# A fused attention and FFN kernel: each FFN window moved one iteration later, with x2 kept in DRAM

## The edit

Attention of tile i is now put together with window i-2. Two attention tiles run alone at the start and three windows alone at the end. To make room for this, and since windows now read rows of `x2` that are two tiles old, `x2` is stored to DRAM (`x2d`) after it is computed and read back in halves into one buffer `xrl` of 512 KB before the output addition. `xqw` gets a third slot. `hpre` goes from five slots to four, `accP` and `accN` from 512 columns to 256 (so that the maximum and minimum are taken in pieces of 256), `accF` and `s2row` go and use `accP` and a row of `tad`, and small constants share tiles. The waits follow the new distances.

```diff
-        x2 = sb("x2", [128, 5 * 1024], F32)
+        x2 = sb("x2", [128, 2 * 2048], F32)
+        xrl = sb("xrl", [128, 1024], F32)
-        xqw = sb("xqw", [128, 2 * 8 * 258], BF16)
+        xqw = sb("xqw", [128, 3 * 8 * 258], BF16)
-        hpre = sb("hpre", [128, 5 * 258], BF16)
+        hpre = sb("hpre", [128, 4 * 258], BF16)
-        accP = sb("accP", [128, 512], BF16)
-        accN = sb("accN", [128, 512], BF16)
-        accF = sb("accF", [128, 256], BF16)
-        s2row = sb("s2row", [1, 256], F32)
+        accP = sb("accP", [128, 256], BF16)
+        accN = sb("accN", [128, 256], BF16)
...
@@ attn_gen: x2
-                if i > 1:
-                    q.wait("v", "gp", P_out[i - 2][1 - s])
+                if i > 1 and s == 0:
+                    q.wait("v", spn, SP_cnt[i - 2])
...
+                q.wait("sy", "dv", P_x2[i][s])
+                q.wait("sy", spn, SP_cnt[i - 2] if i > 1 else 0)
+                SP_cnt[i] = q.op("sy", lambda e, S, s=s, i=i: e.dma_start(
+                    out=x2d[i * TT + 128 * s:i * TT + 128 * (s + 1), :],
+                    in_=x2s(i, s)), sem=spn, k=16)
...
@@ attn_gen: xqw
-                if s == 0 and i > 0:
-                    q.wait("a", "pe", PE_w1[i - 1][31])
+                if s == 0 and i > 1:
+                    q.wait("a", "pe", PE_w1[i - 2][31])
                 if s == 0:
-                    dst = xqv[:, par, :, 129:257]
+                    dst = xqv[:, i % 3, :, 129:257]
                 else:
-                    dst = xqv[:, 1 - par, :, 1:129]
+                    dst = xqv[:, (i + 1) % 3, :, 1:129]
...
@@ win_gen
             emit_z8b(f - 1)
+            if f >= 1:
+                pv = P_out[f - 1][1] if f - 1 < ntr else P_out[f - 1][0]
+                q.wait("sy", "gp", pv)
+            q.wait("sy", "rl", RL_cnt[f - 1])
+            if have_a:
+                q.wait("sy", "sp%d" % ((f - 1) % 2), SP_cnt[f - 1])
+                RL_cnt[f] = q.op("sy", lambda e, S, f=f: e.dma_start(
+                    out=xrl[:, :],
+                    in_=x2d[(f - 1) * TT + 128:(f - 1) * TT + 256, :]),
+                    sem="rl", k=16)
...
-                if c >= 5:
-                    q.wait("a", "dv", V_cv[f][c - 5])
+                if c >= 4:
+                    q.wait("a", "dv", V_cv[f][c - 4])
                 A_evh[f][c] = q.op("a", lambda e, S, c=c, off=off: e.activation(
-                    hpre[:, 258 * (c % 5):258 * (c % 5 + 1)], pE[:, off:off + 258],
+                    hpre[:, 258 * (c % 4):258 * (c % 4 + 1)], pE[:, off:off + 258],
                     AF.Identity), sem="ac")
...
-                        for hh in (0, 512):
-                            gsl = h4[:, 256 * (cp - 3) + hh:256 * (cp - 3) + hh + 512]
+                        for hh in range(4):
+                            gsl = h4[:, 256 * (cp - 3 + hh):256 * (cp - 2 + hh)]
...
-            q.op("v", lambda e, S: e.tensor_tensor(
-                accP[:, 0:256], accP[:, 0:256], accP[:, 256:512], OP.max))
-            q.op("v", lambda e, S: e.tensor_tensor(
-                accN[:, 0:256], accN[:, 0:256], accN[:, 256:512], OP.min))
-            q.drain("v")
...
@@ emit_z8b
             for s in subs:
+                if s == 1 and have_b:
+                    if have_a:
+                        q.wait("sy", "gp", P_out[f][0])
+                    q.wait("sy", "rl", RL_cnt[f])
+                    q.wait("sy", "sp%d" % (f % 2), SP_cnt[f])
+                    RL_cnt[f] = q.op("sy", lambda e, S, f=f: e.dma_start(
+                        out=xrl[:, :],
+                        in_=x2d[f * TT:f * TT + 128, :]), sem="rl", k=16)
+                q.wait("g", "rl", RL_cnt[f])
+                q.drain("g")
                 dst = stgF[:, 1024 * s:1024 * (s + 1)]
-                x2src = x2s(f - 1, 1) if s == 0 else x2s(f, 0)
-                P_out[f][s] = q.op("g", lambda e, S, dst=dst, x2src=x2src:
-                                   e.tensor_tensor(dst, x2src, dst, OP.add),
+                P_out[f][s] = q.op("g", lambda e, S, dst=dst:
+                                   e.tensor_tensor(dst, xrl[:, :], dst, OP.add),
                                    sem="gp")
...
         for i in range(ntr):
-            if i > 0:
-                run_interleaved(attn_gen(i), win_gen(i - 1))
+            if i > 1:
+                run_interleaved(attn_gen(i), win_gen(i - 2))
             else:
-                for _ in attn_gen(0):
+                for _ in attn_gen(i):
                     pass
         if ntr > 0:
-            for _ in win_gen(ntr - 1):
-                pass
-            for _ in win_gen(ntr):
-                pass
+            for f in range(max(0, ntr - 2), ntr + 1):
+                for _ in win_gen(f):
+                    pass
             emit_z8b(ntr)
```

More of the change, by code:

```diff
@@ L38, in __init__ @@
                                    "swi", "gd", "gp", "pe", "dv", "ac",
-                                   "ad", "vd")}
+                                   "ad", "vd", "sp0", "sp1", "rl")}
     def do(self, qn, f):
@@ L75, in build_program @@
     w2s = nc.dram_tensor("w2s", [128, 32 * D], BF16, kind="Internal").ap()
+    x2d = nc.dram_tensor("x2d", [T_TOK, D], F32, kind="Internal").ap()
     q = Q()
@@ L95, in build_program @@
         wcons = sb("wcons", [128, 4], F32)
-        wtot = sb("wtot", [1, 4], F32)
         stgA = sb("stgA", [128, 1024], F32)
@@ L112, in build_program @@
         h4 = sb("h4", [128, 32 * 256], BF16)
-        hpre = sb("hpre", [128, 5 * 258], BF16)
+        hpre = sb("hpre", [128, 4 * 258], BF16)
         k2i = sb("k2i", [128, 2 * 512], I32)
         bc2 = sb("bc2", [128, 256], BF16)
-        accP = sb("accP", [128, 512], BF16)
-        accN = sb("accN", [128, 512], BF16)
-        accF = sb("accF", [128, 256], BF16)
-        s2row = sb("s2row", [1, 256], F32)
+        accP = sb("accP", [128, 256], BF16)
+        accN = sb("accN", [128, 256], BF16)
         w2sb = sb("w2sb", [128, 2048], BF16)
         stt = sb("stt", [128, STT_COLS], F32)
[L122 to L128, removed]
+        wtot = stt.ap()[0:1, C["MX"]:C["MX"] + 4]
+        seedib = sb("seedib", [128, 4], I32)
+        seedi = seedib.ap()[:, 0:2]
+        seedp = seedib.ap()[:, 2:4]
+        consts = sb("consts", [128, 4], F32)
+        rcc = consts.ap()[:, 0:1]
+        rccn = consts.ap()[:, 1:2]
+        onec = consts.ap()[:, 2:3]
+        halfc = consts.ap()[:, 3:4]
         pB = ps_("pB", [128, 512], F32)
@@ L136, in build_program @@
         for s in ("sm", "sx0", "sx1", "so", "sw0", "sw1", "swi", "gd", "gp",
-                  "pe", "dv", "ac", "ad", "vd"):
+                  "pe", "dv", "ac", "ad", "vd", "sp0", "sp1", "rl"):
             sems[s] = st_.enter_context(nc.semaphore(s))
@@ L142, in build_program @@
         pCv = pC.ap().rearrange("p (c w) -> p c w", c=8)
-        xqv = xqw.ap().rearrange("p (b c w) -> p b c w", b=2, c=8)
+        xqv = xqw.ap().rearrange("p (b c w) -> p b c w", b=3, c=8)
         def sc(col, s=0, n=1):
             return stt[:, C[col] + s:C[col] + s + n]
-        def x2slot(i, s):
-            return (i % 2) if s == 0 else 2 + (i % 3)
         def x2s(i, s):
-            slot = x2slot(i, s)
-            return x2[:, 1024 * slot:1024 * (slot + 1)]
+            off = 2048 * (i % 2) + 1024 * s
+            return x2[:, off:off + 1024]
         def x2sh(i, s, h):
-            slot = x2slot(i, s)
-            return x2[:, 1024 * slot + 512 * h:1024 * slot + 512 * (h + 1)]
+            off = 2048 * (i % 2) + 1024 * s + 512 * h
+            return x2[:, off:off + 512]
         q.do("g", lambda e, S: e.memset(ones[:, :], 1.0))
[L160 to L164, removed]
+        q.do("g", lambda e, S: e.memset(rcc, RC))
+        q.do("g", lambda e, S: e.memset(rccn, -RC))
+        q.do("g", lambda e, S: e.memset(onec, 1.0))
+        q.do("g", lambda e, S: e.memset(halfc, 0.5))
         q.drain("g")
@@ L345, in build_program @@
                 scale=wcons[:, ctx.scale_col:ctx.scale_col + 1],
-                bias=rcc[:, 0:1]), sem="ac")
+                bias=rcc), sem="ac")
             ctx.gate[p % 2] = ("ac", a_an)
@@ L474, in build_program @@
         PE_w2, V_bc2, A_ffevD, A_ffevE, V_chF = Z(), Z(), Z(), Z(), Z()
-        P_out, SO_cnt = Z2(), Z()
+        P_out, SO_cnt, SP_cnt, RL_cnt = Z2(), Z(), Z(), Z()
         def emit_ln1_prep(i, wait_dv=0):
@@ L537, in attn_gen @@
             q.wait("t", "ac", A_evT1[i])
-            if i > 1:
-                q.wait("t", "dv", V_bc2[i - 2])
+            if i > 2:
+                q.wait("t", "dv", V_bc2[i - 3])
             for n in range(2):
@@ L588, in attn_gen @@
                 tad[:, 0:512], tad[:, 0:512], AF.Identity,
-                scale=halfc[:, 0:1], bias=halfc[:, 0:1]),
+                scale=halfc, bias=halfc),
                 sem="ac")
@@ L639, in attn_gen @@
                 if s == 1:
-                    if i >= 3:
-                        q.wait("t", "ac", A_ffevD[i - 2])
+                    if i >= 4:
```

(70 more changed lines are left out.)

## What the kernel has to compute

```python
# x: (8, 4096, 1024) float32
def attn(x):                     # gated linear recurrence, state 256
    u = x @ W_in.T
    gates = silu(x @ W_sel_in.T) @ W_sel_out.T
    a_raw, b_raw, c_raw, d_raw = split(gates, 4)
    a, b, c, dg = sigmoid(a_raw), tanh(b_raw), tanh(c_raw), sigmoid(d_raw)
    h_t = a_t * h_prev + b_t * u_t          # scan over time
    return (c * h + d_param * dg * u) @ W_out.T

def ffn(x):                      # quantized activations and weights, hidden 4096
    h = bit_linear(x, w1)                   # 1024 -> 4096
    h = depthwise_conv1d(h, conv_w, conv_b) # 3 taps over time, padding 1
    return bit_linear(silu(h), w2)          # 4096 -> 1024

x = x + layernorm(attn(layernorm(x)))
x = x + layernorm(ffn(layernorm(x)))
```

## Where the time went without the edit

| what | value |
|---|---|
| time, median of 3 runs | 3377.27 us (3374.13 to 3395.11) |
| the profiled execution | 3377.7 us |
| its span on the slowest core (others from 3351.6) | 3376.1 us |
| TensorE, matmul, busy | 1633.8 us, 48% |
| VectorE busy | 1501.6 us, 44% |
| ScalarE busy | 1197.2 us, 35% |
| GpSimd busy | 537.8 us, 16% |
| mean granted TensorE clock, share of full speed | 0.761 |
| read from and written to HBM | 232.85 and 25.17 MB |
| chain that ended last | DVE 26%, DMA 22%, PE 16%, DVEq 11%, ACT 10%, issue 9% |
| chain, attention of tile 0 alone: from L611 to the end of the last transposes, L807 | 430.06 to 493.46 us |
| chain, a boundary: end of the last W2 matmul (L1057), start of the first W1 matmul (L871) | 1332.03 and 1348.86 us |
| chain, the boundary: last transposes of the next tile (L522) | 1347.85 to 1348.86 us |
| chain, attention matmuls between W1 blocks, L542 and L550 | 1.75 and 3.49 us |

### Profiler output for the unedited kernel

One profiled execution on the slowest core, in us unless ns is written; L12 is line 12 of the kernel. 1 busy time (PEld: TensorE's weight loads), 2 busy tenths in 40 slices (PEclk: granted clock), 3 DMA queues, 4 the chain that ended last, 5 costly groups with the idle time before them and its releaser, 6 DMA issues.

```text
span 3376.1 us, 34855 instructions; the slowest of 8 cores (3351.6 to 3376.1 us)
## 1 busy us (share of the span) xinstructions
PE 1633.8 (48%) x8414; PEld 862.8 (26%) x8464; DVE 1501.6 (44%) x4764; ACT 1197.2 (35%) x1929; POOL 537.8 (16%) x817
## 2 busy tenths in 40 slices
PE   0000125455555465556565555555656564655553
PEld 0000013232323141414141414141414141413130
DVE  1024327272717171717272727263636354545161
ACT  2444434242424342424242434242433333323121
POOL 0000011212121211111112121212020202020202
PEclk9999957576868776867776867686768686768675
DMA  6777401313121313030303030303030312121303
GB/s 201 222 214 219 140 19 29 90 32 92 28 81 38 88 35 90 29 97 23 103 20 106 20 106 20 106 19 103 23 97 29 91 35 75 38 79 34 85 28 100
DMA packets 112694, 260.29 MB, mean 77 GB/s; under 512 B 12656, under 2 KB 12656, under 8 KB 112496
## 3 DMA queue, kind: packets, MB, share of 16 engines
q1 hardware_dynamic: 93200, 196.19, 20.0%
q10 hardware_dynamic: 13824, 41.95, 4.2%
q0 software_dynamic: 5472, 19.93, 2.1%
HBM read 232.85 MB, written 25.17 MB: 76 GB/s over the span
## 4 chain that ended last, share of the span: by engine, by line
DVE 26%; DMA 22%; PE 16%; DVEq 11%; ACT 10%; issue 9%; POOL 4%; ACTq 2%; POOLq 1%; SPq 0%
DMA w2sb<-w2s 14%; DVEq L58 11%; PE pD L1057 5%; DVE h L906 5%; PE pE L1057 4%; DVE h L914 4%; DVE h L898 3%; PE pE L871 3%; POOL h L1041 3%; DMA tad<-w2T 3%; DVE accP L933 2%; DMA tbc<-w2T 2%; DMA w2s<-selh 1%; POOLq L58 1%; ACTq L58 1%
## 5 line engine op out<-in xcount | busy, mean ns | idle before, releaser
L1057 PE MATMUL pD<-w2sb,h 128*128 128x512 bf16 x1006 | 437.1, 528 | 537.6 <-DMA w2sb<-w2s 357.1
L871 PE MATMUL pE<-xqw,w1t 128*128 128x258 bf16 x4352 | 561.6, 291 | 143.6 <-ACT hpre L880 139.8
L871 PEld LDWEIGHTS pE<-xqw,w1t 128*128 128x128 bf16 x4352 | 447.4, 104 | 252.3 <-issue 165.1
L1057 PE MATMUL pE<-w2sb,h 128*128 128x512 bf16 x1008 | 447.7, 538 | 46.9 <-DMA w2sb<-w2s 27.2
L826 DVE COPY xqw<-xqw 128x8 bf16<-128x8 bf16 x16 | 3.0, 187 | 830.7 <-ACT xqw L819 830.7
L880 ACT ACTIVATE hpre<-pE 128x258 bf16<-128x258 f32 x544 | 184.9, 386 | 510.8 <-DVE h L914 441.7
L1041 POOL TENSOR_SCALAR h<-k2i,onec,rccn 128x512 bf16<-128x512 int32 x272 | 266.7, 989 | 611.3 <-ACT k2i L1037 611.3
L1037 ACT ACTIVATE k2i<-h,rcc 128x512 int32<-128x512 bf16 x272 | 192.9, 720 | 359.2 <-DVE h L1026 262.4
L1057 PEld LDWEIGHTS pD<-w2sb,h 128*128 128x128 bf16 x1024 | 73.8, 103 | 886.8 <-issue 886.6
L898 DVE TENSOR_SCALAR h<-hpre,cwt,cbt 128x256 bf16<-128x256 bf16 x544 | 186.4, 407 | 116.3 <-ACT hpre L880 103.4
L819 ACT ACTIVATE xqw<-pC 128x1024 bf16<-128x1024 f32 x32 | 33.3, 1039 | 563.6 <-PE pC L807 563.6
(11 more groups left out here) (184 smaller groups left out, 2150.7 us busy)
## 6 DMA issues: line engine op xcount, KB each, us to landing
w2sb<-w2s SPq DMA_DIRECT2D x544, 256.0 KB, 2.7
tad<-w2T ACTq DMA_DIRECT2D x32, 512.0 KB, 5.2
xin<-x SPq DMA_DIRECT2D x16, 1024.0 KB, 5.3
tbc<-w2T ACTq DMA_DIRECT2D x32, 512.0 KB, 4.3
stgF<-w1T POOLq DMA_DIRECT2D x32, 512.0 KB, 4.7
stgF<-w1T SPq DMA_DIRECT2D x32, 512.0 KB, 4.8
out<-stgF SPq DMA_DIRECT2D x32, 512.0 KB, 2.9
w2s<-stgb ACTq DMA_DIRECT2D x16, 256.0 KB, 4.9
```

The source lines that it names most:

```text
L871: lambda e, S, c=c, k=k, off=off, pf=pf: e.matmul(pE[:, off:off + 258], w1t[:, 4096 * k + 128 * c:4096 * k + 128 * (c + 1)], xqv[:, pf, k, :],
L1057: coff=coff: e.matmul(bank[:, 512 * jj:512 * (jj + 1)], h4[:, 256 * c + 128 * s:256 * c + 128 * (s + 1)], w2sb[:, coff:coff + 512], start= ...
```

## Timing with the edit

Change in run time: +5.9%.

The changed kernel takes 3577.46 us (median of 10 runs, 3574.79 to 3587.89), the kernel before beside it 3375.25 us (10 runs). The ratio is 1.0594, with a 95% interval of 1.0576 to 1.0613: 5.9% slower, 200 us. The profiled execution has a span of 3573.4 us against 3376.1, which is 197 us more.

A forecast was written before the change was run, and what follows sets the result against it. VectorE was taken to pace the first FFN matmul stage and W2 transfers the second. Terms of 62 + 70 + 45 + 15 = 192 us on 3377 led to a forecast of 3560 us, range 3475 to 3625.

The forecast's parts named there:

- No gain from the later window: Boundary between attention and window: the extra iteration removes only the halo-column wait, which does not end last; gain of nothing.
- The way to the other side: Early halo lets W1 matmuls start in the 16 us after the last W2 matmul; about 220 us returned, some 3350 us.
- The ends: Start and end of the loop: one overlapped iteration fewer, one attention tile and one window run alone; about +62 us.
- The pieces of 256: Maximum and minimum in the first FFN stage: 0.6 us more per group, +4 us in each of 17 windows, +70.
- Four hpre slots: W1 stage: a group's fourth block is multiplied only after the convolution, mostly hidden; +3 us a window, about +45.
- The x2 traffic: W2 stage: 2 MB a tile delays a W2 transfer or two; +1 us each iteration, +15.

## Afterwards

### Why the prediction was right, and which terms were off

The forecast was 3560 us in a range of 3475 to 3625 (its terms add up to 192 us, which on 3377 is 3569), and the kernel took 3577 against 3375: 5.9% slower. The main cause is the room in SBUF that was taken from the first FFN stage of every window: `hpre` with four slots instead of five, and the running maximum and minimum in pieces of 256 columns instead of 512. With both undone and all else of the change left in, the ratio to the kernel before fell from 1.059 to 1.015, and the first stage of an iteration went back from 88.2 to 79.8 us (79.9 before). The rest of the loss is the un-overlapped work at the two ends. (The kernels with parts of the change were timed on a second chip, on which the kernel before took 3343 us; ratios are to the kernel before on the same chip, and their intervals are 0.5 to 0.9 per cent to either side. The changed kernel itself was not timed there.)

Point by point:

- **No gain from the later window: right.** I argued that the wait for the halo columns does not end last, because each engine keeps its order of work. In the changed kernel the first W1 matmul of the window again starts when the last transposes of the next tile end (1652.11 us in the chain; they ran 1651.10 to 1652.11). With attention of tile i put together with window i-1 again and all else as changed, the first stage stayed at 88.2 us and the kernel took 3471.1 us, a ratio of 1.038 instead of 1.059. The way to the other side that I named, a W1 stage that starts in the 16 us between the last W2 matmul and the first W1 matmul, did not happen.
- **The ends (one overlapped iteration fewer, one attention tile and one window alone), +62 us: right.** By the marks of the two traces a lone attention tile is 79.5 us, a lone window 155.5, and the iteration that goes is 171.0: 64 us. The kernel with both shrinks undone, whose first stage is that of the kernel before, was 49 us over the kernel before, with an interval of 20 to 78.
- **The pieces of 256, +70 us: right.** A maximum and minimum of 256 columns takes 0.57 us, four of them 2.3 against 1.7 us for two of 512. Alone on the kernel before they cost 58 us (ratio 1.0174; 41 to 76 us) and 4.5 us in the first stage. In one iteration of the changed kernel, 8.6 us more from the start of the first convolution to the end of the last maximum and minimum (68.5 against 59.9 us, from the timelines) less 4.7 us of waits leaves 3.9 us a window, 66 us in 17.
- **Four hpre slots, +45 us: the mechanism right, the size too small.** With four slots the fourth block of a group is multiplied and evicted only after the convolution (the refill). I put that at 3 us a window: 1 in the second group, 2.3 where the attention matmuls stand between blocks, and nothing elsewhere. The page of the profile has the whole: VectorE's idle time ahead of the convolution's first step went from 116.3 to 197.0 us, 81 more. In the overlapped windows it grew by 5.1 us on average: 1.6 in the second group, 2.2 in the third, behind the attention matmuls, and 1.3 in the later groups, where I had counted nothing. The fifth slot given back alone returned 2.2%, 74 us with some 20 of uncertainty. I had taken the refill at TensorE's pace in the middle of the stage, 0.93 us for eight matmuls, and let it hide behind 2.3 us of maximum and minimum in the later groups. In some of them it does not hide, because the eight matmuls ran at a lower granted clock:

The changed kernel, four stretches that hold one refill each: stretch, us, busy time of PE, PEld, DVE, ACT and POOL, then the granted clock (and the DMA share and GB/s).

```profile
1665.30:1666.40 1.10, 1.06 (x10) 0.96 (x11) 0.00 (x0) 0.45 (x2) 0.00 (x0) 1.00 0.75 302
1682.70:1683.90 1.20, 1.14 (x9) 0.95 (x10) 1.01 (x5) 0.47 (x2) 0.00 (x0) 0.82 0.06 14
1696.90:1698.70 1.80, 1.75 (x8) 0.98 (x8) 1.49 (x7) 0.46 (x2) 0.00 (x0) 0.56 0.00 0
...
1716.20:1718.10 1.90, 1.86 (x8) 1.34 (x10) 1.48 (x6) 0.45 (x2) 0.00 (x0) 0.50 0.00 0
```

  At a granted clock of 1.00 (2.4 GHz) the eight matmuls take 1.06 us, at 0.50 (1.2 GHz) 1.86. TensorE had idled 5.53 us before the last of these. The next convolution then waits 0.86 us behind the maximum and minimum, in the third stretch 0.73, in the second 0.24. The second group, which has no maximum and minimum to hide behind, shows the price of the clock whole: VectorE waits 2.33 us for it where the refill takes 1.06, and 3.15 us where it takes 1.88; seven of the 14 overlapped windows are of the slower kind.
- **The x2 traffic, +15 us: not there; the round trip gave time back.** I had let it delay a W2 transfer or two in each iteration. The part of an iteration with the W2 transfers went from 92.7 to 91.7 us, and a W2 chunk lands in 2.7 us in both. The transfer of x takes 8.9 us instead of 5.3, but nothing waits for it. What I did not see is that the read-back moves GpSimd's second output addition, which in the kernel before holds up the first step of VectorE's first convolution. That step's busy time fell from 186.4 to 168.4 us, 18 less.

So by the traces the parts are 64 us for the ends, 66 for the pieces, 81 for the slots and 18 less for the step beside GpSimd: 193 of the 197 us between the two spans. The forecast of 192 came this near with some luck: the slots' term was 36 us too small, and the term of the x2 traffic 33 too large.

How much each shrink costs depends on the other. Four slots alone on the kernel before cost 4.5%, pieces of 256 alone 1.7%, both 4.9%: a group costs the longer of the refill and the maximum and minimum, so the second shrink mostly fills time that the first has opened.

### What to carry to other kernels

A ring of buffers that is filled one at a time and emptied in groups wants one slot more than the group, unless the refill is hidden: the fifth slot here holds a block of the next group, without which the last block of that group is multiplied and evicted only after the whole group before it is done. These 516 bytes per partition were worth 74 us in the changed kernel, and on the kernel before 104 us with pieces of 256 (ratios of 1.0485 and 1.0174) and 150 us with pieces of 512. Before memory is taken from an inner stage for a longer distance between outer stages, look in the trace for what ends last at the boundary; taking away a wait that the program order of an engine already covers gives nothing, while the stage of distance here added a lone tile and a lone window, 64 us. When two shrinks act on the same interval, time them together as well as alone.

### What was not expected of the hardware

- Four VectorE `tensor_scalar` operations of 128x256 bf16 take 1.12 us, but 2.9 to 3.5 us beside two GpSimd additions of 128x1024 f32 (2.35 us each), in the kernel before and in the three kernels that only shrink its buffers. Nearly all of it is one operation, which ends just after the second addition. The kernel before, all operations of this line (ns, shortest, median, longest), and one that is held up, with the addition beside it:

```profile
L898 DVE TENSOR_SCALAR h<-hpre,cwt,cbt x544: 334/345/2390, 503.6 to 3277.2; 128x256 bf16<-128x256 bf16 x182
...
1357.11 2.35 POOL L1116 TENSOR_TENSOR stgF<-x,stgF 128x1024 f32<-128x1024 f32 x1
...
1357.16 2.39 DVE L898 TENSOR_SCALAR h<-hpre,cwt,cbt 128x256 bf16<-128x256 bf16 x1
```

  The Trainium skill, page "SBUF — State Buffer", section "Who interferes with whom", says that GpSimd contends with VectorE in a two-port mode, which a `tensor_scalar` can take, for a shared pair of ports, and that whichever issues first keeps the pair for its whole instruction while the other is fully blocked. The trace agrees: the addition began 0.05 us ahead of the operation, and the operation ended less than 0.1 us after it. That this `tensor_scalar` was in such a mode no run here shows.
- For that reason reading `x2` back from DRAM was worth time as long as `hpre` had four slots: with both shrinks in and the old pairing, the kernel that keeps `x2` in SBUF has a first stage of 91.0 us and took 3505.0 us, and the one that sends it through DRAM 88.2 us and 3471.1 us. On average the stage is 2.1 us shorter, of which 1.5 are in the convolution's own operations. The second addition waits for its transfer and so comes later, partly or wholly in VectorE's wait for the second group. With the new pairing it reaches into that group's operations in 11 of 17 windows (1.4 to 3.2 us instead of 1.12). The third slot of `xqw` differs between the two kernels as well and was not tried alone. With five slots and pieces of 512 VectorE waits 1.1 us for the second group and not 2.3 to 3.2, the second addition reaches into that group in 12 of 17 windows, and nothing is gained: the stage is 79.8 us with the round trip and 79.9 without.
- The granted clock enters a wait for a small refill, and the idle time just before does not alone decide it. In two windows of the changed kernel TensorE idled 3.47 us and then ran eight W1 matmuls: in one they took 1.06 us at a granted clock of 1.00 (2.4 GHz), in the other 1.88 us at 0.50 (1.2 GHz):

```profile
1665.34 1.06 PE L884 MATMUL pE<-xqw,w1t 128*128 128x258 bf16 x8 [3.47 <-ACT hpre L893]
...
1305.26 1.88 PE L884 MATMUL pE<-xqw,w1t 128*128 128x258 bf16 x8 [3.47 <-ACT hpre L893]
```
